# The feed-forward projections multiply high weights with high and low token parts in one 512-column product

**Profiler page.** How to read it: one execution, slowest core, us unless ns; L and a number is a source line. 1 busy time by engine, 2 the same in 40 slices (tenths; PEclk the granted TensorE clock), 3 DMA queues, 4 the chain that set the end, 5 groups by cost and what they waited for, 6 DMA issues and landing times. The chain is left out here.

```text
span 2000.0 us, 35207 instructions
## 1 busy us (share of the span) xinstructions
PE 1935.9 (97%) x13398; PEld 1784.5 (89%) x13398; DVE 1248.5 (62%) x2224; ACT 898.8 (45%) x1364; POOL 878.0 (44%) x448
## 2 busy tenths in 40 slices
PE   7999999899999987999999899999999999999998
PEld 6989889788988976999999798999999999999998
DVE  5353543545445366787887777666666666666664
ACT  4344434434344354555555444444444444444442
POOL 0111112111111223555555545666666666666664
PEclk9999999999999997999999989999999999999999
DMA  7311101311111133545597399999999999999990
GB/s 226 101 32 43 38 27 53 98 51 32 43 38 38 36 101 90 143 139 147 141 207 185 69 176 168 195 185 189 191 190 195 184 187 195 187 188 194 186 182 22
DMA packets 336308, 254.55 MB, mean 127 GB/s; under 512 B 52388, under 2 KB 327142, under 8 KB 336136
## 3 DMA queue, kind: packets, MB, share of 16 engines
q1 hardware_dynamic: 336136, 252.25, 60.6%
HBM read 251.14 MB, written 1.05 MB: 126 GB/s over the span
## 5 line engine op out<-in xcount | busy, mean ns | idle before, releaser
L1619 POOL TENSOR_TENSOR f_w_lo<-f_wt,f_w_hi 128x1024 fp32r<-128x1024 f32 x198 | 536.9, 2712 | 312.7 <-ACT f_w_hi L1615 308.6
L70 PE MATMUL bank<-t_xn_hi,f_w_hi 128*128 128x256 f32 (+1 forms) x2120 | 598.2, 282 | 5.2 <-issue 2.2
L71 PE MATMUL bank<-t_xn_lo,f_w_hi 128*128 128x256 f32 (+1 forms) x2120 | 595.0, 281 | 0.0
L72 PE MATMUL bank<-t_xn_hi,f_w_lo 128*128 128x256 f32 (+1 forms) x2120 | 594.7, 281 | 0.0
L70 PEld LDWEIGHTS bank<-t_xn_hi,f_w_hi 128*128 128x128 f32 (+1 forms) x2120 | 401.5, 189 | 12.0 <-issue 3.0
L71 PEld LDWEIGHTS bank<-t_xn_lo,f_w_hi 128*128 128x128 f32 (+1 forms) x2120 | 401.5, 189 | 5.1
L72 PEld LDWEIGHTS bank<-t_xn_hi,f_w_lo 128*128 128x128 f32 (+1 forms) x2120 | 401.3, 189 | 0.0
L1615 ACT ACTIVATE f_w_hi<-f_wt 128x1024 fp32r<-128x1024 f32 x297 | 314.1, 1057 | 81.3 <-DVE f_wt L1605 81.2
L1605 DVE STREAM_TRANSPOSE f_wt<-f_nat 128x512 f32<-128x512 f32 x396 | 245.7, 678 | 0.0
L1804 DVE TENSOR_TENSOR f_sgc<-bank,r_comb 128x256 f32<-128x256 f32 x99 | 42.0, 424 | 258.0 <-ACT bank L1720 253.3
L1720 ACT ACTIVATE bank<-bank 128x256 f32<-128x256 f32 x99 | 36.4, 368 | 336.8 <-PE bank L72 336.7
(11 more groups left out here) (304 smaller groups left out, 4153.1 us busy)
## 6 DMA issues: line engine op xcount, KB each, us to landing
f_nat<-in_L_ffn_w SPq DMA_DIRECT2D x352, 256.0 KB, 6.7
f_rows<-in_L_attn_in_proj_w SPq DMA_DIRECT2D x264, 128.0 KB, 2.9
m_nat_c<-in_L_attn_out_proj_w SPq DMA_DIRECT2D x32, 512.0 KB, 4.1
f_cols<-in_L_ffn_w SPq DMA_DIRECT2D x32, 512.0 KB, 11.3
f_rows<-in_L_ffn_w SPq DMA_DIRECT2D x32, 512.0 KB, 11.4
a_w_nat<-in_L_xattn_Wo SPq DMA_DIRECT2D x31, 512.0 KB, 3.7
f_cols<-in_L_ffn_w SPq DMA_DIRECT2D x32, 384.0 KB, 8.5
f_nat<-in_L_ffn_shared_w SPq DMA_DIRECT2D x44, 256.0 KB, 6.5
```

Source lines behind the costliest of these rows:

```text
L70: pe.matmul(out, sh, mh, start=first and i == 0, stop=False)
L71: pe.matmul(out, sh, ml, start=False, stop=False)
L72: mm = pe.matmul(out, sl, mh, start=False, stop=last and i == n - 1)
L1619: return eng.tensor_tensor(f.w_lo[:, at.par, w, :], f.wt[:, at.par, w, :], f.w_hi[:, at.par, w, :].bitcast(F32), ALU.subtract)
```

**Starting point.**

| what | value |
|---|---|
| time, median of three | 2001.18 us |
| the profiled execution: its time, its span | 2002.09 us, 2000.0 us |
| TensorE busy over the span | 1935.9 us (97%) |
| VectorE, ScalarE, GpSimd busy | 1248.5 (62%), 898.8 (45%), 878.0 us (44%) |
| ring, 1400 to 1600 us: TensorE, VectorE, ScalarE, GpSimd busy | 200.00, 137.26, 89.64, 130.71 us |
| ring, 1400 to 1600 us: products | 1440, or 24 steps of 60 |
| ScalarE 128x256 silu on a bank (L1720) | 368 ns |
| VectorE 128x256 multiply from a bank (L1804, L1809) | 425, 401 ns |
| VectorE idle ahead of L1804, 1400 to 1600 us | 63.1 us in 24 steps |

**Reference program.**

```python
def _L0_ffn_ref(x, gate_w, w1, w2, shared_w1, shared_w2):   # x: 2 x 128 tokens of 1024
    shared_out = _silu_and_mul(xf @ shared_w1.T) @ shared_w2.T
    logits = xf @ gate_w.T
    probs = jax.nn.softmax(logits.astype(jnp.float32), axis=-1)
    routing_weights, selected = jax.lax.top_k(probs, TOP_K)
    combine = jnp.zeros((T, E), jnp.float32).at[jnp.arange(T)[:, None], selected].add(routing_weights)
    gate_up = jnp.einsum('th,eoh->teo', xf, w1)
    act = _silu_and_mul(gate_up)
    moe_out = jnp.einsum('te,tei,ehi->th', combine, act, w2)
    return (moe_out + shared_out).reshape(B, S, Hd)
```

**Patch.** The high and low token parts now lie side by side, so that one product of 512 columns with the high weights gives high x high in the bank's first half and high x low in its second. The low weights still meet the high tokens in a product of 256 columns. Since the second half of the bank is now taken, ScalarE copies it to SBUF, VectorE adds it to the first half, and silu and the multiplication work in place on the sum. ScalarE copies the down weights between the gate's copy and silu. The gate bank is now free for its next use only when the silu result was weighted.

```diff
@@ -953,6 +953,20 @@
                              (t.xn_hi[:, k, :], t.xn_lo[:, k, :])) for k in range(KD)], True, True)
 
 
+def project_both(pe, t, f, bank, w, s):
+
+
+    ks = [slice(k * P, (k + 1) * P) for k in range(KD)]
+    for k in range(KD):
+        both = t.xn[:, k, :, :].rearrange("p v s -> p (v s)")
+        if k == 0:
+            pe.matmul(bank[:, :], f.w_hi[:, s, w, ks[k]], both, start=True, stop=False)
+        mm = pe.matmul(bank[:, 0:TOK], f.w_lo[:, s, w, ks[k]], t.xn_hi[:, k, :], start=False, stop=False)
+        if k:
+            mm = pe.matmul(bank[:, :], f.w_hi[:, s, w, ks[k]], both, start=False, stop=k == KD - 1)
+    return mm
+
+
 def accumulate(pe, t, f, hi, lo, s, first, last):
 
     for b in range(BATCH):
@@ -1633,7 +1647,8 @@
         sem("rt_" + x) for x in ("comb", "cturned", "cThi", "cTlo", "spread", "sread"))
     ALL_MADE = 8
     TURN_AT, SPREAD_AT = 5, 6
-    gate_filled, silu_done, weighted, up_filled = (sem("ffn_" + x) for x in ("gate", "silu", "weighted", "up"))
+    gate_filled, gate_copied, gate_summed, silu_done, weighted, up_filled, up_copied, up_summed = (
+        sem("ffn_" + x) for x in ("gate", "gcopied", "gsummed", "silu", "weighted", "up", "ucopied", "usummed"))
     act_ready, act_hi, act_lo, summed, y_ready, stored = (
         sem("ffn_" + x) for x in ("act", "acthi", "actlo", "summed", "y", "stored"))
     GBK, UBK = (t.bank[4], t.bank[5]), (t.bank[6], t.bank[7])
@@ -1714,10 +1729,14 @@
                 high(act, f, at, w).then_inc(hi_done, 1)
 
             def silu(at):
-                act.wait_ge(gate_filled, at.times(1, 1))
-                if has(at, -2):
-                    act.wait_ge(weighted, at.times(1, -1))
-                act.activation(silu_of(at), GBK[at.par][:, 0:TOK], ACT.Silu).then_inc(silu_done, 1)
+                act.wait_ge(gate_summed, at.times(1, 1))
+                act.activation(silu_of(at), silu_of(at), ACT.Silu).then_inc(silu_done, 1)
+
+            def keep_cross(at, v, filled, copied, summed_up):
+                act.wait_ge(filled, at.times(1, 1))
+                if has(at, -1):
+                    act.wait_ge(summed_up, at.times(1, 0))
+                act.activation(f.cross[:, v, :], (UBK if v else GBK)[at.par][:, TOK:2 * TOK], ACT.Copy).then_inc(copied, 1)
 
             def act_high(at):
                 act.wait_ge(act_ready, at.times(1, 1))
@@ -1740,8 +1759,10 @@
                 if has(at, 2):
                     hi(at.after(2), 1, up_turned, up_hi, up_filled)
                 if has(at, 1):
+                    keep_cross(at.after(1), 0, gate_filled, gate_copied, gate_summed)
+                    hi(at.after(1), 2, cols_turned, cols_hi, summed)
                     silu(at.after(1))
-                    hi(at.after(1), 2, cols_turned, cols_hi, summed)
+                    keep_cross(at.after(1), 1, up_filled, up_copied, up_summed)
 
             def weigh_experts():
                 act.wait_ge(max_ready, 1)
@@ -1775,8 +1796,10 @@
             high_xn(0, 1)
             high_xn(1, 0)
             high_xn(1, 1)
+            keep_cross(At(0), 0, gate_filled, gate_copied, gate_summed)
+            hi(At(0), 2, cols_turned, cols_hi, summed)
             silu(At(0))
-            hi(At(0), 2, cols_turned, cols_hi, summed)
+            keep_cross(At(0), 1, up_filled, up_copied, up_summed)
             over_steps(act, LEAD, body, 0)
 
         @block.vector
@@ -1798,16 +1821,21 @@
                 dve.wait_ge(gate_hi, at.times(1, 1))
                 low(dve, f, at, 0).then_inc(gate_lo, 1)
 
+            def sum_gate(at):
+                dve.wait_ge(gate_copied, at.times(1, 1))
+                dve.tensor_tensor(silu_of(at), GBK[at.par][:, 0:TOK], f.cross[:, 0, :], ALU.add).then_inc(gate_summed, 1)
+
             def weigh(at):
                 dve.wait_ge(silu_done, at.times(1, 1))
                 share = r.comb[:, bass.ds(at.pair(), 1), :].rearrange("p a s -> p (a s)")
                 dve.tensor_tensor(f.sgc[:, at.par, :], silu_of(at), share, ALU.mult).then_inc(weighted, 1)
 
             def activate(at):
-                dve.wait_ge(up_filled, at.times(1, 1))
+                dve.wait_ge(up_copied, at.times(1, 1))
+                dve.tensor_tensor(act_of(at), UBK[at.par][:, 0:TOK], f.cross[:, 1, :], ALU.add).then_inc(up_summed, 1)
+                dve.wait_ge(up_summed, at.times(1, 1))
                 dve.wait_ge(weighted, at.times(1, 1))
-                dve.tensor_tensor(act_of(at), UBK[at.par][:, 0:TOK], f.sgc[:, at.par, :],
-                                  ALU.mult).then_inc(act_ready, 1)
+                dve.tensor_tensor(act_of(at), act_of(at), f.sgc[:, at.par, :], ALU.mult).then_inc(act_ready, 1)
 
             def act_low(at):
                 dve.wait_ge(act_hi, at.times(1, 1))
@@ -1840,6 +1868,8 @@
                                       ALU.subtract).then_inc(combT_lo, 1)
                 if at.r is None and at.phase == SHARED_STEPS - LEAD - 1:
                     dve.wait_ge(spread_read, 4)
+                if has(at, 1):
+                    sum_gate(at.after(1))
 
             def read_logits():
                 dve.wait_ge(logits_filled, 1)
@@ -1905,6 +1935,7 @@
                     at = (slice(None), slice(4 * g, 4 * g + 4), slice(b * SEQ, (b + 1) * SEQ))
                     dve.tensor_tensor(t.xn_lo[at], bank, t.xn_hi[at].bitcast(F32), ALU.subtract).then_inc(xn_lo, 1)
             turn_cols(At(0))
+            sum_gate(At(0))
             dve.wait_ge(made, 1)
             over_steps(dve, LEAD, body, 0)
             dve.wait_ge(summed, STEPS)
@@ -1919,12 +1950,12 @@
             def gate(at):
                 pe.wait_ge(gate_lo, at.times(1, 1))
                 if has(at, -2):
-                    pe.wait_ge(silu_done, at.times(1, -1))
+                    pe.wait_ge(weighted, at.times(1, -1))
                 if at.r is None and at.phase == TURN_AT + 2:
                     pe.wait_ge(combT_lo, 1)
                 if at.r is None and 0 <= at.phase - SPREAD_AT - 2 < 2:
                     pe.wait_ge(spread_read, 2 * (at.phase - SPREAD_AT - 2) + 1)
-                project(pe, t, f, GBK[at.par][:, 0:TOK], 0, at.par).then_inc(gate_filled, 1)
+                project_both(pe, t, f, GBK[at.par], 0, at.par).then_inc(gate_filled, 1)
 
             def up(at):
                 pe.wait_ge(up_lo, at.times(1, 1))
@@ -1932,7 +1963,7 @@
                     pe.wait_ge(act_lo, at.times(1, -1))
                 if at.r is None and 0 <= at.phase - SPREAD_AT - 2 < 2:
                     pe.wait_ge(spread_read, 2 * (at.phase - SPREAD_AT - 2) + 2)
-                project(pe, t, f, UBK[at.par][:, 0:TOK], 1, at.par).then_inc(up_filled, 1)
+                project_both(pe, t, f, UBK[at.par], 1, at.par).then_inc(up_filled, 1)
 
             def add_up(at):
                 pe.wait_ge(cols_lo, at.times(1, 1))
@@ -2019,8 +2050,8 @@
         t = Tensors()
         sb = maker(whole, "t_")
         t.x_res = sb("x_res", [P, BATCH, DM])
-        t.xn_hi = sb("xn_hi", [P, KD, TOK], F32R)
-        t.xn_lo = sb("xn_lo", [P, KD, TOK], F32R)
+        t.xn = sb("xn", [P, KD, 2, TOK], F32R)
+        t.xn_hi, t.xn_lo = t.xn[:, :, 0, :], t.xn[:, :, 1, :]
         t.ident = sb("ident", [P, P])
         t.ones = sb("ones", [P, P])
         t.tri = sb("tri", [P, P])
@@ -2198,6 +2229,7 @@
             r.sel = sb("sel", [EXPERTS, PAIRS, P], F32R)
             r.combT_hi = sb("combT_hi", [EXPERTS, TOK], F32R)
             r.combT_lo = sb("combT_lo", [EXPERTS, TOK], F32R)
+            f.cross = sb("cross", [P, 2, TOK])
             lent = f.cols[1][:, :, :].rearrange("p b i -> p (b i)")
             r.xn = lent[:, 0:BATCH * DM].rearrange("p (b d) -> p b d", b=BATCH)
             r.sel_f = lent[0:EXPERTS, 2 * DM:3 * DM].rearrange("e (q p) -> e q p", q=PAIRS)
```

**Estimate beforehand.** TensorE's stream of products was taken to bound the ring. From 2001.18 us, 7.4 us of router lateness and 1.5 us of allowances, less 8.1 us gained, gave 2002.0 us, 8 in 10 between 1994.0 and 2010.0 us.

**Effect.** New time over old: 1.0061, so slower.

The change makes the kernel slower: 2013.39 us, the median of four runs (2011.85 to 2015.42), against 2000.95 us (2000.33 to 2001.73) for the kernel before, whose median has moved by 0.2 us with a fourth run. The ratio is 1.0061, with a 95% interval of 1.0049 to 1.0074. The profiled execution spans 2011.4 us, against 2000.0 us before.

The account below looks back on a forecast made before the run.

Parts of the forecast that it names:

- the steady ring keeps TensorE's pace: Ring after the router's steps: a VectorE step grows from 5.7 to about 7.6 us, under TensorE's 8.25 us.
- The gain of TensorE: Ring products: one of 512 columns for two of 256, sixteen times a step, gains 0.09 us a step, 8.1 us over 92 steps.
- The lateness in the router's steps: VectorE beside the router: 1.4 to 1.5 us a step over nearly six steps, less 1.64 us idle, about 7.4 us later.
- The added operations and the silu wait: VectorE, each step: two additions of about 0.42 us and about 0.45 us of waiting; 1.4 to 1.5 us in router's steps.
- The idle time of 1.64 us: VectorE at the start of the router's stretch: 1.64 us of idle time, taken off the added work there.
- the 9 us of idle time: TensorE in the router's stretch: it was to idle some 9 us there.
- The allowance for the lower clock: TensorE after idling in the router's stretch: a granted clock of 0.50, 1.2 GHz, allowed for with 1 us.
- the copies of the spread shares: Copies of the spread shares: 0.5 us allowed for them.
- The sum: Whole kernel: 2001.18 + 7.4 + 1.5 - 8.1 = 2002.0 us, no change that counts.
- The way to a slower end: Router's steps: dearer VectorE-ScalarE exchange and TensorE at 1.2 GHz for several steps, 5 us more, 2007 us; chance of slower 0.30.

**Why the prediction was wrong.**

**The measured outcome and its main cause.** The kernel went from 2000.95 to 2013.39 us, 12.4 us slower, where 2002.0 us was forecast. The loss arises in the first eight of 99 ring steps. There VectorE also does the router's work, and before the change it had no idle time between the weightings of steps 2 and 6. With these eight steps left as they were, the kernel took 2000.35 us. In them the copies, additions and the wait for silu make VectorE later. Its lateness moves GpSimd's two weight subtractions next to each other and under the router's operations, which they hold up. With GpSimd's subtractions cut to 8 of 1024 columns in these steps, the changed kernel took 2001.51 us and the kernel before 2000.48 us, the latter in a single run, so the cost of the change falls from 12.4 to 1.0 us. Neither the added operations nor GpSimd's hold makes the loss alone: together they use up the time that TensorE had in hand.

**That the steady ring keeps TensorE's pace** held. VectorE's idle time fell from 2.62 to 1.68 us a step, and no wait for VectorE shows there. At the turn of the loop the change cost a further 0.9 us, of which 0.6 us are a wait for VectorE; the forecast did not have this.

**The gain of TensorE** was forecast as 0.09 us a step and 8.1 us in all. This term was mis-sized. A pair of a 512-column and a 256-column product takes 0.349 us and the three 256-column products took 0.350 us; the step fell from 8.35 to 8.31 us, and the 91 steps after step 7 gained about 3.6 us, of which 2.7 us are left after the cost at the turn of the loop. With the products changed alone, without copies and sums, the kernel took 1997.55 us, a gain of 3.5 us over the 2001.01 us measured beside it. The error was in the price of a 512-column product. The forecast had 0.228 us, from a step of 8.333 us, which is 200 us over 24 steps; but that window doesn't hold a whole number of steps, and by the starts of steps 59 and 98 a step took 8.347 us. In its new place, ahead of a 256-column product, it took 0.231 to 0.235 us, about as much as the two products that it replaces (0.233 us).

**The lateness in the router's steps** was forecast as 7.4 us: 1.4 to 1.5 us for each of nearly six steps, less VectorE's idle time of 1.64 us ahead of step 2. It was 12.7 us, by the start of the gate of step 7 (1219.62 to 1232.33 us). This is the step that failed most. Its parts are these.

- The added operations and the silu wait cost nearly what was said. From step 5 to step 6, where the router has no work, VectorE's step is 6.97 us against 5.64, 1.33 us more. Over the four steps from 2 to 6 this makes 5.3 us, and 0.4 us more up to the product that TensorE waits for.
- At step 2 the lateness was already 2.5 us. The idle time of 1.64 us that the forecast took off did not absorb anything: VectorE still waits for silu there, now 1.99 us. ScalarE comes to the router's exponential 1.67 us later, because it waits for the later VectorE, and the cross copy and the down weights' copy (1.3 us together) now stand ahead of silu. Behind these it loads the table for silu anew (1.28 us). Before, that load was hidden, as it ended 0.32 us before TensorE had filled the gate bank; now silu starts right behind it, 2.56 us later than before.
- The largest part that the forecast had at nothing is 4.5 us. It is the router's operations that GpSimd holds up. Their excess over the short form was 7.1 us before (2.29 us twice, 1.94 and 1.85 us) and is 11.6 us after (2.30, 2.28, 2.50, 2.51, 2.54 and 1.83 us). The forecast took the durations before as fixed. They depend on when the operation starts against GpSimd's.

The parts sum to 5.3 + 0.4 + 2.5 + 4.5 = 12.7 us. TensorE waited in more places than the one that the forecast counted: 7.9 us ahead of the down products of steps 3, 4 and 5, and 2.7 us ahead of the gate of step 7. These 10.6 us are near the 9 us of idle time that was forecast, but by another way.

**The allowance for the lower clock** was near. The gate of step 7 took 4.45 us from its first product to its release, against 3.07 us before, with a granted clock of 0.70 in that stretch. That is 1.4 us. Forecast were 1.0 us for this and 0.5 us for the copies of the spread shares, which cost nothing visible.

**The sum.** In terms of the forecast: 12.7 us of lateness for 7.4, 1.4 for 1.5, and a gain of 2.7 for 8.1. This gives 11.4 us, the difference of the spans, where the forecast had 0.8. The way to a slower end that it named, an exchange dearer than counted and a lower clock, points to the right side, but it gave 2007 us and it didn't have GpSimd in it.

**How GpSimd comes in.** The operations of 128x256 values that become long are those with both inputs in SBUF, while an addition with one input in a bank keeps its 0.43 us in the middle of GpSimd's work. Small ones become long too, and not only those with two inputs: a multiplication of 128x2 values in SBUF by a constant took 0.17 us with GpSimd's subtractions cut, and 0.85 us before and 1.54 us after the change, ending with GpSimd's subtraction each time. When VectorE's sum was moved ahead of its gate subtraction, to hide the wait for silu, that subtraction took 2.90 us instead of 1.18 in five steps, and the kernel took 2021.81 us, 8.4 us more. Of this, GpSimd's hold accounts for 5.3 us (16.9 us in all against 11.6); besides, the moved sum waited 4.24 and 2.22 us for ScalarE's copy, ahead of the router's work. When silu was written to SBUF instead of the bank, the weighting took up to 2.25 us instead of 0.42, the hold of the router's operations rose from 7.1 to 11.7 us, and the kernel with the new products alone took 2007.74 us; with silu in the bank it took 1997.55 us. The Trainium skill states this rule on the page "SBUF — State Buffer", section "Who interferes with whom": a VectorE instruction with two SBUF inputs contends with a GpSimd instruction that reads SBUF, the ports that the two share are an exclusive lock, and the order of issue decides which of them blocks. The traces agree: one of the router's operations of 128x256 took 2.50 us instead of 0.43 and ended 0.28 us behind GpSimd's work, and GpSimd's subtraction took 3.05 us instead of 2.41 where it started second. By that rule the router's comparisons were at risk before any run; only their place against GpSimd's work was to be worked out.

**What to carry to other kernels.**

A reserve that the steady state has may be missing in the stage where another task shares the engine. Cost an added operation in the fullest stage, and look for what TensorE waits for there. Durations of VectorE operations that read SBUF alone aren't constants when GpSimd works beside them: read each one's shortest and longest duration, and ask what a shift of some microseconds puts under them. Merging two products of half the width saved next to nothing here (0.349 us for 0.350), as the time went by columns.

**What the runs showed of the hardware.**

- A VectorE operation of 128x256 with both inputs in SBUF took 0.42 to 0.43 us alone and 0.98 to 2.61 us where it started while GpSimd subtracted 128x1024 values; a scalar-tensor operation of only 128x16 took 0.17 us alone and up to 2.22 us, and a multiplication of 128x2 by a constant 0.17 us alone and up to 1.90 us. The profile shows such a hold as busy time, not as idle time.
- The other direction exists as well: GpSimd's subtraction took 2.41 us alone and 3.05 us where it started while VectorE's subtraction of 128x1024 ran.
- A product of 512 columns took 0.228 us from start to start among its like and 0.231 to 0.235 us ahead of one of 256, and the pair of 512 and 256 columns 0.349 us. Products with only 32 columns followed each other at 0.112 us, hardly faster than those of 256 columns at 0.117 us.
